# Row maxima of two heads at once on two row tiles, with two two-bank PSUM slots that the transpositions share

### What is the reference?

```python
# layer 0 (causal); layer 2 is the same without the mask, on a normalized input that is also added
q, k, v = heads(x @ Wq + bq), heads(x @ Wk + bk), heads(x @ Wv + bv)   # (2, 16, 1024, 8)
dots = einsum('bhid,bhjd->bhij', q, k) * 8 ** -0.5
dots = where(causal_mask, lowest, dots)                                # layer 0 only
attn = softmax(dots, axis=-1)
out  = einsum('bhij,bhjd->bhid', attn, v)
x    = x + merge(out) @ Wo + bo
```

### What does the change do?

The maxima products of two heads are made as a pair. Each takes the first 64 of the 72 stacked rows, which leaves out the product of the lowest parts of queries and keys; the rows are ordered anew for that, by part and then by dimension. The even head's product uses array rows 0 to 63, the odd head's rows 64 to 127, for which the odd heads' stacks are copied by DMA into tiles of their own (`odd_qs`, `odd_ks`, three of each). In unit 0 both heads stay on rows 0 to 63. A pair goes to one slot of two banks. There are two slots, and the transpositions of maxima and sums, which had `misc`, take a slot in turn with the pairs; VectorE's reductions are one per head as before. The DMA queue of SyncE issues the copies.

```diff
-    chunks = [(h, j, qq, c) for h, (u, Q) in enumerate(halves) for qq in range(4) for j in range(HG)
-              for c in range(2) if not causal or c * W < (4 * Q + qq + 1) * P]
+    chunks = [(h, j, qq, c) for h, (u, Q) in enumerate(halves) for qq in range(4) for pair in (0, 2)
+              for c in range(2) if not causal or c * W < (4 * Q + qq + 1) * P for j in (pair, pair + 1)]
-    ramp = 16 if causal else 7
+    ramp = 16 if causal else 8
+    def pairs_in(t, j):
+        now = range(chunks_until(t - 1), chunks_until(t), 2)
+        return now[j * len(now) // HG:(j + 1) * len(now) // HG]
+    turns = [("pair", i) for i in range(0, chunks_until(-1), 2)] + [("max", 0)]
+    for t in range(NSTEPS):
+        for j in range(HG):
+            turns += [("pair", i) for i in pairs_in(t, j)]
+            if j == 1:
+                turns += [("max", h) for h in range(1, len(halves)) if turn_at[h] == t]
+        turns += [("sums", h) for h in range(len(halves)) if last_step[h] + 2 == t]
+    turns.append(("sums", len(halves) - 1))
+    turn_of = {turn: n for n, turn in enumerate(turns)}
...
-            m_ps = m.ps("m_ps", [P, BANKS, W])
+            m_ps = m.ps("m_ps", [P, 2, 2, W])
             o_ps = m.ps("o_ps", [P, W])
-            misc = m.ps("misc", [P, W])
+            def slot(what, n):
+                return m_ps[:, turn_of[what, n] % 2]
...
+                    def copy_odd(u):
+                        r, o = u % R, u % RO
+                        if u > RO:
+                            sp.wait_ge(max_full, chunks_to[NQ * (u - RO) + NQ - 1])
+                        for Q in range(NQ):
+                            sp.wait_ge(stacks_in[Q][r], (48 if Q else 64) * (u // R + 1))
+                            if Q == 0:
+                                sp.dma_start(odd_ks[o][P // 2:P, :, :],
+                                                 ks[r][0:P // 2, 1::2, :]).then_inc(odd_in[Q][o], 16)
+                            sp.dma_start(odd_qs[o][P // 2:P, Q, :, :],
+                                             qs[r][0:P // 2, Q, 1::2, :]).then_inc(odd_in[Q][o], 16)
...
                     load_unit(1)
                     load_shift(0)
+                    copy_odd(1)
                     load_unit(2)
                     load_unit(3)
+                    copy_odd(2)
+                    copy_odd(3)
...
                             load_unit(u + R - 1)
+                        if u and (Q, k) == in_unit[NS // 2] and u + R - 1 < U:
+                            copy_odd(u + R - 1)
...
+                    def wait_slot(what, n):
+                        if turn_of[what, n] < 2:
+                            return
+                        before, last = turns[turn_of[what, n] - 2]
+                        if before == "pair":
+                            pe.wait_ge(max_taken, last + 2)
+                        else:
+                            pe.wait_ge(misc_free, use_of[before, last] + 1)
-                    def maximum(i):
-                        if i >= BANKS:
-                            pe.wait_ge(max_taken, i - BANKS + 1)
-                        mm = nc.tensor.matmul(m_ps[:, i % BANKS, 0:end], qs[u % R][0:ROWS, Q, j, qq * P:(qq + 1) * P],
-                                              ks[u % R][0:ROWS, j, c * W:c * W + end], start=True, stop=not diagonal)
+                    def maxima(i):
+                        if u == 0:
+                            stacks = [(qs[0][0:P // 2, Q, j + n, q_at], ks[0][0:P // 2, j + n, c * W:c * W + end])
+                                      for n in range(2)]
+                        else:
+                            stacks = ((qs[u % R][0:P // 2, Q, j, q_at], ks[u % R][0:P // 2, j, c * W:c * W + end]),
+                                      (odd_qs[u % RO][P // 2:P, Q, j // 2, q_at],
+                                       odd_ks[u % RO][P // 2:P, j // 2, c * W:c * W + end]))
+                        to = slot("pair", i)
+                        wait_slot("pair", i)
+                        for n, (queries, keys) in enumerate(stacks):
+                            mm = nc.tensor.matmul(to[:, n, 0:end], queries, keys,
+                                                  start=True, stop=not diagonal)
...
+                        if diagonal:
+                            for n in range(2):
+                                nc.tensor.matmul(to[:, n, end - P:end], mask[:, 0, :], mask[:, 1, :],
+                                                 start=False, stop=True).then_inc(max_full, 1)
...
                     def turn_max(h):
                         pe.wait_ge(neg_max_ready, h + 1)
-                        if use:
-                            pe.wait_ge(misc_free, use)
+                        wait_slot("max", h)
...
                     def turn_sums(h):
                         pe.wait_ge(sums_moved, h + 1)
-                        pe.wait_ge(misc_free, use_of["sums", h])
+                        wait_slot("sums", h)
```

More of the change, by code:

```diff
@@ L152, in narrow_attention @@
     NQ = S // W
-    R = 4
+    R, RO = 4, 3
     BANKS = 3
@@ L157, in narrow_attention @@
     q_dram = nc.dram_tensor(f"{name}_q_parts", [B, NQ, 3, G * DH, HG, W], BF16, kind="Internal").ap()
-    k_dram = nc.dram_tensor(f"{name}_k_parts", [B, G * DH, 3, HG, S], BF16, kind="Internal").ap()
+    k_dram = nc.dram_tensor(f"{name}_k_parts", [B, G, 3, DH, HG, S], BF16, kind="Internal").ap()
     in_unit = [(Q, k) for Q in range(NQ) for k in range(4 * Q + 4 if causal else TB)]
@@ L192, in narrow_attention @@
             ks = [m.sb(f"ks{r}", [STACK, HG, S], BF16) for r in range(R)]
+            odd_qs = [m.sb(f"odd_qs{r}", [P, NQ, 2, W], BF16) for r in range(RO)]
+            odd_ks = [m.sb(f"odd_ks{r}", [P, 2, S], BF16) for r in range(RO)]
             vb = [m.sb(f"vb{b}", [P, TB, HG, 32]) for b in range(B)]
@@ L222, in narrow_attention @@
             stacks_in = [[m.sem(f"stacks_in{Q}_{r}") for r in range(R)] for Q in range(NQ)]
+            odd_in = [[m.sem(f"odd_in{Q}_{r}") for r in range(RO)] for Q in range(NQ)]
             max_full = m.sem("max_full")
@@ L253, in store @@
                         for c in range(3):
-                            sp.dma_start(k_dram[b, :, c, :, :], parts[:, 2 * b + 1, c, :]).then_inc(stored, 16)
+                            sp.dma_start(k_dram[b, :, c].rearrange("g d j n -> g (d j) n"),
+                                         parts[:, 2 * b + 1, c, :]).then_inc(stored, 16)
                         sp.wait_ge(stored, 80 * (b + 1))
                     def load_unit(u):
-                        r, b, rows = u % R, u % B, slice(u // B * DH, (u // B + 1) * DH)
+                        r, b, g = u % R, u % B, u // B
                         if u >= R:
                             sp.wait_ge(scores_full, (u - R + 1) * NS * HG)
-                        src = k_dram[b, rows].rearrange("d c j n -> (d c) (j n)")
+                        src = k_dram[b, g].rearrange("c d j n -> (c d) (j n)")
                         sp.dma_start(ks[r][0:ROWS, :, :].rearrange("p h n -> p (h n)"),
@@ L265, in load_unit @@
                             for a in range(3):
-                                src = q_dram[b, Q, a, rows].rearrange("d j n -> d (j n)")
+                                src = q_dram[b, Q, a, g * DH:(g + 1) * DH].rearrange("d j n -> d (j n)")
                                 sp.dma_start(qs[r][3 * DH * a:3 * DH * (a + 1), Q, :, :].rearrange("p h n -> p (h n)"),
-                                             src[:, None, :].to_broadcast([DH, 3, HG * W])
+                                             src[None, :, :].to_broadcast([3, DH, HG * W])
                                              ).then_inc(stacks_in[Q][r], 16)
+                    def copy_odd(u):
[9 more added lines that the diff above has]
+                                             qs[r][0:P // 2, Q, 1::2, :]).then_inc(odd_in[Q][o], 16)
                     def load_shift(h):
@@ L349, in project_v @@
                     def project_v(g):
-                        if g >= BANKS:
-                            pe.wait_ge(v_moved, g - BANKS + 1)
                         for c in range(4):
                             t = 4 * g + c
-                            mm = nc.tensor.matmul(m_ps[:, g % BANKS, c * P:(c + 1) * P], xT[:, t * P:(t + 1) * P],
+                            mm = nc.tensor.matmul(m_ps[:, g // 2, g % 2, c * P:(c + 1) * P], xT[:, t * P:(t + 1) * P],
                                                   w_sb[:, 2, :], start=True, stop=True)
@@ L359, in maximum @@
                         h, j, qq, c = chunks[i]
                         u, Q = halves[h]
-                        if i >= BANKS:
-                            pe.wait_ge(max_taken, i - BANKS + 1)
-                        qt = 4 * Q + qq
-                        end = width(Q, qq, c)
-                        diagonal = causal and c * W <= qt * P < (c + 1) * W
-                        mm = nc.tensor.matmul(m_ps[:, i % BANKS, 0:end], qs[u % R][0:ROWS, Q, j, qq * P:(qq + 1) * P],
```

(50 more changed lines are left out.)

### Where does the old version spend its time?

One profiled execution on the slowest core, in us unless ns is written; L12 is line 12 of the kernel. 1 busy time (PEld: TensorE's weight loads), 2 busy tenths in 40 slices (PEclk: granted clock), 3 DMA queues, 4 the chain that ended last, 5 costly groups with the idle time before them and its releaser, 6 DMA issues. The chain is left out here.

```text
span 3809.3 us, 60417 instructions
## 1 busy us (share of the span) xinstructions
PE 3183.1 (84%) x22101; PEld 1516.1 (40%) x22105; DVE 2374.9 (62%) x4262; ACT 1773.5 (47%) x3301; POOL 328.4 (9%) x503
## 2 busy tenths in 40 slices
PE   5998945589994275834999999998998899999997
PEld 2444312223332164632444444444555444444443
DVE  5774884588885533333766666666434576677676
ACT  2665310257772032411665666665222565666663
POOL 1010000200001535032000000000000000000000
PEclk6998977789997698966999999999999899999998
DMA  3001018310002196043000000000000000000000
GB/s 101 27 27 41 0 44 180 98 51 27 14 1 115 58 257 191 29 122 91 12 12 12 12 11 9 13 12 2 22 17 23 17 12 13 12 7 13 12 12 14
DMA packets 132918, 166.29 MB, mean 44 GB/s; under 512 B 18968, under 2 KB 103976, under 8 KB 130856
## 3 DMA queue, kind: packets, MB, share of 16 engines
q1 hardware_dynamic: 110592, 133.08, 12.1%
q10 hardware_dynamic: 15936, 16.83, 1.6%
q0 software_dynamic: 6144, 12.86, 1.2%
HBM read 103.08 MB, written 42.47 MB: 38 GB/s over the span
## 5 line engine op out<-in xcount | busy, mean ns | idle before, releaser
L903 DVE TENSOR_REDUCE a_neg_max<-a_s_ps 128x1 f32<-128x1024 f32 x512 | 627.0, 1225 | 196.4 <-PE a_s_ps L765 196.1
L765 PE MATMUL a_s_ps<-a_keys,a_q_own 64*128 64x512 f32 x1024 | 557.0, 625 | 42.8 <-issue 32.3
L871 ACT ACTIVATE a_probs<-a_s_ps,a_neg_max 128x1024 f32<-128x1024 f32 x512 | 573.9, 1121 | 12.9 <-DVE a_neg_max L903 12.9
L835 PE MATMUL a_o_ps<-a_probsT,a_values 128*64 128x512 f32 x2048 | 566.7, 617 | 0.0
L913 DVE COPY a_probsT<-a_t_ps 128x512 f32<-128x512 f32 x512 | 354.1, 692 | 333.9 <-PE a_t_ps L848 333.4
L765 PE MATMUL a_s_ps<-a_keys,a_q_swap 64*128 64x512 f32 x1024 | 557.1, 625 | 0.0
L882 ACT COPY a_probsT<-a_t_ps 128x512 f32<-128x512 f32 x512 | 300.0, 586 | 496.0 <-PE a_t_ps L848 489.4
L848 PEld LDWEIGHTS a_t_ps<-all_ident,a_probs 64*128 64x128 f32 x8192 | 295.9, 139 | 419.6 <-issue 414.5
L848 PE MATMUL a_t_ps<-all_ident,a_probs 64*128 64x64 f32 x8192 | 365.7, 229 | 0.4 <-DVE a_probsT L913 0.3
L518 DVE TENSOR_REDUCE a2m_part_max<-a2m_m_ps 128x1 f32<-128x512 f32 x512 | 318.5, 684 | 50.8 <-PE a2m_m_ps L366 46.9
L487 ACT ACTIVATE a2m_probs<-a2m_s_ps 128x512 f32<-128x512 f32 x512 | 265.6, 602 | 132.1 <-PE a2m_s_ps L391 132.1
(11 more groups left out here) (420 smaller groups left out, 4379.4 us busy)
## 6 DMA issues: line engine op xcount, KB each, us to landing
f1f_gates<-f_fs SPq DMA_DIRECT2D x64, 256.0 KB, 9.7
a_q_swap<-a_q_own SPq DMA_DIRECT2D x64, 256.0 KB
f3q_slots<-f3qt_zeros SPq DMA_DIRECT2D x12, 816.0 KB, 10.8
f3ql_block_rows<-f3q_slots SPq DMA_DIRECT2D x36, 272.0 KB
f3ql_w<-in_f_qkv_w ACTq DMA_DIRECT2D x72, 128.5 KB, 3.0
f3ql_w<-in_f_qkv_w SPq DMA_DIRECT2D x72, 128.5 KB, 3.4
f3q_results<-f3ql_result SPq DMA_DIRECT2D x36, 256.0 KB, 3.9
a0m_ks<-a_k_parts SPq DMA_DIRECT2D x8, 576.0 KB
```

What stands on the lines that cost most here:

```text
L765: mm = nc.tensor.matmul(s_ps[:, n % 2, half * W:(half + 1) * W], q[half], keys[b][half * DH:(half + 1) * DH, 0 if shared_keys else e, :], ...
L835: mm = nc.tensor.matmul(o_ps[half * DH:(half + 1) * DH, :], values[vb][:, kt, 0:DH] if shared_keys else values[vb][:, kt, e * DH:(e + 1) * ...
L871: nc.scalar.activation(probs[:, n % 4, :], s_ps[:, n % 2, :], ACT.Exp, bias=neg_max[:, n % 4:n % 4 + 1], accum_out=den[:, at % 4, n % 4:n ...
L903: nc.vector.tensor_reduce(neg_max[:, n % 4:n % 4 + 1], s_ps[:, n % 2, :], AX_X, ALU.max, negate=True).then_inc(max_ready, 1)
```

### How fast was the old version?

| what | value |
| --- | --- |
| median of three runs | 3814.33 us (3811.54 to 3822.97) |
| the profiled execution's own time | 3811.07 us |
| its span | 3809.3 us |
| TensorE busy | 3183.1 us (84%) |
| VectorE busy | 2374.9 us (62%) |
| ScalarE busy | 1773.5 us (47%) |
| reductions of maxima in a2 | 512, 318.5 us busy |
| reductions of maxima in a0 | 384, 188.6 us busy |
| maxima products of a0 | first at 47.6 us, last at 318.7 us |
| maxima products of a2 | first at 755.3 us, last at 1131.8 us |

### What happened to the run time?

The edit cost 2.3% of the run time.

The changed kernel takes 3903.86 us (median of five, 3898.44 to 3911.99) beside 3811.93 us for the kernel before in the same job. The ratio is 1.0231, with a 95% interval of 1.0212 to 1.025.

What follows compares the result with a forecast made beforehand. TensorE alone was taken to bound the first narrow attention, TensorE with VectorE close behind the second. Gains of 22 us in the second and 20 us in the first gave 3814 - 42 = 3772 us, between 3750 and 3806.

Steps and rivals of the forecast that it cites:

- The copies of the odd heads ... I give them nothing.: Narrow attentions: the copies of the odd heads are small and issued half a unit ahead, so no time was counted.
- A pair saves one product's 0.22 us of TensorE, 49 us in the second attention.: Second attention: 448 maxima products become 224 overlapping pairs, each saving 0.22 us, 49 us of TensorE in all.
- VectorE's idle time caps the gain.: Second attention: VectorE's idle 34.9 of 320 us limits the gain to about 38 us over the attention.
- Each transposition holds a pair back for up to one reduction, covered by taking 22 of 38 us.: Second attention: transpositions, two per half unit, take slots in turn with pairs, and TensorE awaits exponentials; gain taken: 22 us.
- 20 us of gain in the first attention.: First attention: 336 products of 384 columns on average save 28 us of TensorE, masks staying; 20 us taken.
- The way to the other side: 64 transpositions each hold TensorE, then VectorE, 1.36 us: 87 us lost against some 66 won, about 3835 us; slower 0.09.

### Why was the prediction wrong?

The forecast was 3772 us, 42 us faster; the kernel came out at 3903.86 us, 92 us slower than the 3811.93 us measured beside it. The main cause is the start of the two narrow attentions, up to the end of their first halves: it takes 54.9 of the 88.1 us between the profiled spans. Half of that, 28.2 us, is the new DRAM layout of the key parts, whose stores kept only two tenths of the DMA engines busy: with the layout spread again, stores and loads, the kernel took 3874.77 us, 29.1 us less. The other 32.2 us lie behind the first halves: 10.7 in the second attention, where the gain of the pairs was all but missing and the transpositions took longer, and 21.5 in the first, most of it not explained.

- **"The copies of the odd heads ... I give them nothing."** This step, all transfers at nothing, cost most. The steady issue half a unit ahead was looked at, and the start was not, where the first scores wait for stores, loads and row maxima one after the other. The key stores were not priced at all: the diff changes their order in DRAM, and they fell from about 350 to about 100 GB/s. The first copies also stand ahead of the second transfer of row maxima on SyncE's queue. With the copies of units 2 and 3 moved behind that transfer and unit 0 on 72 rows, on top of the spread layout, the kernel took 3859.71 us; the two edits were not told apart. Together the three edits undid 35.5 of the 54.9 us. The other 19.4 us stay open: the loads of a unit, which the new row order changed as well, took 16 to 17 us in place of 12 to 13, and from the first scores of the second attention on, TensorE ran at its lower clock for 31.8 us in that kernel, against 9.1 before the change.
- **A pair saves one product's 0.22 us of TensorE, 49 us in the second attention.** The pair does overlap: its two products start 0.01 us apart. But a change between products of 75 and of 64 rows adds 0.10 us, and each pair has one on either side, so two scores and a pair take 0.86 us where four products took 0.88. The cost was isolated in the kernel before: with 64 instead of 72 rows in each maxima product and nothing else changed, score and maxima products started 0.32 us apart instead of 0.22, and the kernel took 4030.73 us. There the weight load of a product, 0.09 to 0.10 us, starts with the product and no longer 0.21 us ahead of it. The Trainium skill ("TensorEngine Tiling (Array Packing)", Key Properties) says that a change of the tiling mode, unlike a change of tile, drains TensorE. The 0.10 us each time is in line with that; the trace shows the late weight load, not the drain itself. With both heads made one after the other on 72 rows in the same slots, a half of the second attention took 24.8 us beside 24.1 with pairs: 0.7 us for 16 pairs, so 0.04 us a pair in place of 0.22. In the first attention a unit was shorter without pairs, 34.3 us beside 35.1 to 36.6.
- **VectorE's idle time caps the gain.** It was never reached: VectorE is busy 275.86 of 320 us in the second attention, less than the 285.14 before.
- **Each transposition holds a pair back for up to one reduction, covered by taking 22 of 38 us.** The mechanism was right and its size was not. A half has eight steps. Five ordinary ones became 0.13 us shorter (2.72 beside 2.85 us), the two with a transposition went from 3.28 and 2.96 to 3.95 and 3.62 us, and one more went from 2.85 to 2.92. That makes 24.1 us beside 23.3, so more than the gain is lost. With single products in three banks and a bank of its own for the transpositions, the two long steps shrank by 0.48 and 0.79 us, against single products in the shared slots, and the kernel went from 3904.86 to 3888.53 us.
- **20 us of gain in the first attention.** It lost 21.5 us behind its first half instead. Single products leave 2.3 of the 3.1 to 4.6 us by which a unit grew, and a bank of their own for the transpositions leaves 2.2; with neither pairs nor shared slots, 13.8 of the 21.5 us remain. Issuing the products in twos, in a new order, and the changed transfers are what is left, not told apart.
- **The way to the other side** (64 transpositions at 1.36 us each, 87 us in all) named the shared slots and overstated them: undoing them gave some 16 us. The kernel did end on that side, and mostly for a reason that the prediction did not name.

### What carries over to other kernels?

A change of layout that serves one engine changes every transfer that writes or reads it: compare the outermost sizes of each store and load, and look at the start of a stage, where nothing hides them, before giving them nothing. With one pair on row tiles between full-height products, the two switches took back almost all that the pair saved; whether several pairs in a row fare better was not tried. A bank shared by two uses in a fixed order makes each use wait for the other's reader, so price it in the step where it happens and not as a share of the gain.

### What did the runs show of the hardware?

- A switch between products of 75 and 64 rows cost 0.10 us of TensorE at the upper clock; the weight load of 0.09 to 0.10 us then started with its product, where between products of 75 and 72 rows it started 0.21 us ahead.
- TensorE stayed at the lower of its two clocks (granted 0.50, 1.2 GHz) for 34.4 us in which it was busy all of the time, making 64-row products one at a time between the others. With 72 rows in those products it rose to 2.4 GHz 9.9 us after the same point in one kernel, but only after 32.2 and 31.8 us, all of them busy, in two others. In the kernel before with 64 rows, a half of 50.7 us ran wholly at the lower clock, with TensorE busy 50.70 us, and a later half of the same products took 29.2 us at the upper one. The row count thus does not settle when the clock rises, and a full TensorE is no sign that its clock is up; the granted clock of the stretch has to be read.
- The same 0.8 MB of key stores took some 8 us at about 100 GB/s, with two tenths of the DMA engines busy, where the query stores just ahead ran at 350 GB/s.
